# Perceptron output turned in TensorE's transposing form, and its layer norm made in four pieces with ScalarE's help

**Trace summary.** One profiled execution on the slowest core, in us unless ns is written; L12 is line 12 of the kernel. 1 busy time (PEld: TensorE's weight loads), 2 busy tenths in 40 slices (PEclk: granted clock), 3 DMA queues, 4 the chain that ended last, 5 costly groups with the idle time before them and its releaser, 6 DMA issues.

```text
span 947.7 us, 24324 instructions
## 1 busy us (share of the span) xinstructions
PE 848.4 (90%) x8837; PEld 534.8 (56%) x8837; DVE 683.1 (72%) x1624; ACT 307.9 (32%) x715; POOL 72.1 (8%) x139
## 2 busy tenths in 40 slices
PE   2367888888887889999999999999999999999997
PEld 1157777777777465455455554554555545555554
DVE  7859999999994476667667766666667666676664
ACT  1565767677675633111111122111101211111111
POOL 2212212122210200000000000000000000000000
PEclk9988999999999567999999999999999999999999
DMA  4443545454451300000000000000000000000001
GB/s 115 128 119 122 169 127 169 137 157 152 141 167 40 64 1 3 0 2 1 1 1 1 1 1 1 1 1 1 1 1 1 1 1 1 1 1 1 1 6 29
DMA packets 29861, 44.25 MB, mean 47 GB/s; under 512 B 15875, under 2 KB 16031, under 8 KB 29798
## 3 DMA queue, kind: packets, MB, share of 16 engines
q1 hardware_dynamic: 22200, 39.88, 13.3%
q0 software_dynamic: 4224, 1.90, 1.5%
q10 hardware_dynamic: 3374, 1.63, 0.7%
HBM read 41.26 MB, written 2.12 MB: 46 GB/s over the span
## 4 chain that ended last, share of the span: by engine, by line
PE 60%; DVE 1%; ACT 1%; issue 1%
PE ps L1338 52%; PE ps L1321 4%; PE ps L1356 3%; PE ps L1024 1%; DVE sum L1534 1%; ACT other L1457 0%; ACT hN L1444 0%; ACT bB L1444 0%; DVE ua L1594 0%; DVE ua L1572 0%; DVE hc L1597 0%; ACT hTp L1432 0%
## 5 line engine op out<-in xcount | busy, mean ns | idle before, releaser
L1338 PE MATMUL ps<-C,vs 125*128 125x500 f16 (+1 forms) x2625 | 515.8, 352 | 0.0
L1338 PEld LDWEIGHTS ps<-C,vs 125*128 125x128 f16 x2625 | 240.0, 98 | 239.1 <-issue 1.6
L1457 ACT ACTIVATE other<-ps 64x250 f32<-64x250 f32 (+1 forms) x195 | 71.4, 366 | 428.5 <-PE ps L1338 427.4
L688 DVE TENSOR_TENSOR hot<-digits,iotas 128x2560 f16<-128x2560 f16 x125 | 185.0, 1482 | 8.8 <-PE ps L757 7.1
L1534 DVE TENSOR_TENSOR sum<-ps,other 64x250 f32<-64x250 f32 (+1 forms) x195 | 78.9, 405 | 124.7 <-ACT other L1457 122.8
L757 PE MATMUL ps<-hot 128*128 128x125 f16 x1250 | 98.5, 225 | 36.6 <-DVE hot L688 29.4
L808 ACT ACTIVATE C<-ps 125x625 f32 (+1 forms) x125 | 89.9, 719 | 66.4 <-PE ps L757 65.0
L757 PEld LDWEIGHTS ps<-hot 128*128 128x128 f16 x1250 | 78.8, 100 | 49.2 <-issue 24.5
L536 ACT ACTIVATE C<-ps 125x500 f32 (+3 forms) x175 | 88.7, 540 | 16.6 <-PE ps L516 16.2
L510 PE MATMUL ps<-hs,C 125*128 125x129 f16 x625 | 71.3, 225 | 15.3 <-ACT stageh L543 15.3
L1572 DVE TENSOR_TENSOR ua<-ps,gv 125x256 f32<-125x256 f32 (+1 forms) x105 | 41.2, 392 | 36.5 <-PE ps L1356 36.1
(11 more groups left out here) (188 smaller groups left out, 618.7 us busy)
## 6 DMA issues: line engine op xcount, KB each, us to landing
fx<-in_edge_attr_dram SPq DMA_DIRECT2D x50, 352.0 KB, 3.6
fx<-in_edge_attr_dram SPq DMA_DIRECT2D x25, 384.0 KB, 3.8
fx<-in_edge_attr_dram SPq DMA_DIRECT2D x25, 320.0 KB, 3.6
dk<-in_dst_dram POOLq DMA_DIRECT2D x50, 5.5 KB, 3.3
xa<-in_x_dram ACTq DMA_DIRECT2D x1, 781.2 KB
h_dram<-xca SPq DMA_DIRECT2D x1, 781.2 KB
hin<-h_dram SPq DMA_DIRECT2D x1, 781.2 KB
hc<-in_x_dram SPq DMA_DIRECT2D x1, 781.2 KB
```

The costliest lines, as they stand in the source:

```text
L688: return nc.vector.tensor_tensor(nc_to, digit.unsqueeze(3).broadcast_to([P, blocks, 2, P, HALF]), both_iotas.unsqueeze(1).broadcast_to([P, ...
L1338: last = nc.tensor.matmul(ps[:, at:at + kn * T], source[:, k * 2 * D:(k + 1) * 2 * D], b.C[:, k * s.NP + k0 * T:k * s.NP + (k0 + kn) * T], ...
L1457: last = nc.scalar.activation(other[n % 2][to_row:to_row + D, 0:w], ps[row:row + D, at + k * T:at + k * T + w], ACT.Copy)
```

**Starting point.**

| what | value |
|---|---|
| time, median of three | 950.18 us |
| the profiled execution: its own time, its span | 949.4 us, 947.7 us |
| busy share of the span: TensorE, VectorE, ScalarE | 90%, 72%, 32% |
| chain that ended last: TensorE's share, of it line 1338 | 60%, 52% |
| turning of the perceptron's output, line 1136, matmuls | 50, busy 10.4 us |
| TensorE's granted clock, mean of the run | 0.963 |

**Computes.**

```python
h = jnp.maximum(_layernorm(x, axis=-1), 0.0)
x = x + _L0_gnn_ref(h, edge_attr_64, src, dst, ...)   # mean over edges, 64 -> 128 -> 64, batch norms
h = jnp.maximum(_layernorm(x, axis=-1), 0.0)          # the "second layer norm"
x = x + _L1_gnn_ref(h, edge_index, W1, b1, W2, b2, W3, b3)   # three Chebyshev convolutions, K = 6

def _layernorm(x, axis=-1, eps=1e-05):
    m = jnp.mean(x, axis=axis, keepdims=True)
    v = jnp.var(x, axis=axis, keepdims=True)
    return (x - m) / jnp.sqrt(v + eps)

# end of _L0_gnn_ref
h = jax.nn.relu(_batchnorm(h @ W1 + b1, gamma1, beta1))
h = jax.nn.relu(_batchnorm(h @ W2 + b2, gamma2, beta2))
```

**Modification.** The matmuls that turn the perceptron's output carry `is_transpose=True`. The layer norm behind them is made in four pieces of two chunks (8, 8, 8 and 1 tiles) instead of two of 12 and 13. VectorE makes means, centred values, squares, variances and the reciprocal of the root; its product with that reciprocal and its maximum with zero are gone, and ScalarE makes both in one activation per tile (25 in all) with the reciprocal as a scale for each partition. The reciprocal of piece p comes behind the variances of piece p + 1, and so do ScalarE's activations of piece p behind the root of piece p + 1.

```diff
-    halves = ((0, NCH // 2), (NCH // 2, NCH))
+    pieces = [(c, min(c + 2, NCH)) for c in range(0, NCH, 2)]
+    rstd_c = sem("rstd_c")
...
# TensorE
                     last = nc.tensor.matmul(ps[0:T, at:at + D], b.hT[:, (k0 + k) * T:(k0 + k + 1) * T],
-                                            b.identf[0:D, 0:D], start=True, stop=True)
+                                            b.identf[0:D, 0:D], start=True, stop=True, is_transpose=True)
...
# ScalarE
-            for turn, (c0, c1) in enumerate(halves):
-                layernorm_root(nc, act, s, b, b.stc, var_c, std_c, tiles_of(c0, c1), turn)
+
+            def rectify(piece):
+
+                act.wait_ge(rstd_c, piece + 1)
+                for i in range(*tiles_of(*pieces[piece])):
+                    cols = slice(i * D, (i + 1) * D)
+                    nc.scalar.activation(b.hN[:, cols], b.xcc[:, cols], ACT.Relu, scale=b.stc[:, 3 * G + i:3 * G + i + 1])
+
+            for piece, (c0, c1) in enumerate(pieces):
+                layernorm_root(nc, act, s, b, b.stc, var_c, std_c, tiles_of(c0, c1), piece)
+                if piece:
+                    rectify(piece - 1)
+            rectify(len(pieces) - 1)
...
# VectorE
-            for turn, (c0, c1) in enumerate(halves):
+
+            def root_inverse(piece):
+
+                i0, i1 = tiles_of(*pieces[piece])
+                dve.wait_ge(std_c, piece + 1)
+                nc.vector.reciprocal(b.stc[:, 3 * G + i0:3 * G + i1], b.stc[:, 2 * G + i0:2 * G + i1]).then_inc(rstd_c, 1)
+
+            for piece, (c0, c1) in enumerate(pieces):
                 for n in range(c0, c1):
                     k0, kn = s.chunks[n]
                     dve.wait_ge(a2_turned, n + 1)
                     xj = b.hc[:, k0 * D:(k0 + kn) * D]
                     link(nc.vector.tensor_tensor(xj, xj, ps[0:T, (n % TURNS) * BANK:(n % TURNS) * BANK + kn * D], ALU.add))
                     dve.sem_inc(a2_used, 1)
-                layernorm(nc, dve, chain, s, b.hc, b.xcc, b.sqc, b.stc, b.hN, var_c, std_c, tiles_of(c0, c1), turn)
+                i0, i1 = tiles_of(c0, c1)
+                x, c, sq = (a[:, i0 * D:i1 * D] for a in (b.hc, b.xcc, b.sqc))
+                mean, var = (b.stc[:, k * G + i0:k * G + i1] for k in range(2))
+                link(nc.vector.tensor_reduce(mean, tiles3(x, D), AX.X, ALU.add))
+                link(nc.vector.tensor_scalar(mean, mean, 1.0 / D, None, ALU.mult))
+                link(nc.vector.tensor_tensor(tiles3(c, D), tiles3(x, D), wide(mean, D), ALU.subtract))
+                link(nc.vector.tensor_tensor(sq, c, c, ALU.mult))
+                nc.vector.tensor_reduce(var, tiles3(sq, D), AX.X, ALU.add).then_inc(var_c, 1)
+                if piece:
+                    root_inverse(piece - 1)
+            root_inverse(len(pieces) - 1)
```

More of the change, by code:

```diff
@@ L200, in wide @@
     return ap.unsqueeze(2).broadcast_to([ap.shape[0], ap.shape[1], n])
[L203 to L221, removed]
 def layernorm_root(nc, act, s, b, st, variance_ready, std_ready, tiles=None, turn=0):
```

**Outcome.** The kernel needs nearly the same time, 0.39% less.

The kernel takes 946.75 us after the change (median of ten runs, 945.25 to 948.26) against 950.55 us before (ten runs, 948.94 to 951.45): ratio 0.9961, 95% interval 0.9952 to 0.9970, faster by 0.39%. The profiled execution took 946.22 us, its span is 944.4 us (before 949.4 and 947.7). Every ratio is to executions of the kernel before that were taken beside the kernel named. Of all executions one, of the variant with the last step on VectorE, took 4500.3 us; it counts in that median and not in that ratio.

A forecast was written before the change was run, and what follows sets the result against it. VectorE's first norm half was taken to set the Chebyshev phase's start through TensorE's degree count. With ScalarE last after the change, the phase starts some 4.6 us earlier and the rest follows: 945.6 us, range 943.0 to 948.8.

The forecast's parts named there:

- the last turning: TensorE, ahead of the degree count: last turned chunk, waiting for chunk 3's add, to end near 345.2 us.
- chunk 3's add: VectorE, layer norm: add behind two adds and one short piece, to end near 344.4 us; before at 349.43.
- the count's new end: TensorE, ahead of the Chebyshev phase: degree count to end near 354.3 us, 5.5 us earlier.
- the forecast of faster by over 0.2%: Whole kernel: chance 0.82 of faster by over 0.2%, 0.11 within 0.2%, 0.07 slower.
- The term that was off: ScalarE at the border: ends last, near 355.2 us; with 0.3 us the phase starts near 355.5, some 4.6 earlier.
- ScalarE's last nine activations: ScalarE, end of the layer norm: nine tiles at 0.13 to 0.22 us each, behind a root, until about 355.2 us.
- the rise about as far into the phase as before: TensorE's clock, Chebyshev phase: rise 9 us in; some microseconds off moves the sum by up to half of that.
- The risk that the prediction named: TensorE pausing between count and phase: rise off by 16 us, 8 us lost against 4.6 won, 953.6 us; slower 0.07.

The follow-up runs named there:

- the kernel with ScalarE's tail cut short: Whole change without the norm's last step for the third piece's eight tiles, one early wide activation in their place; output not the reference's; 945.68 us, ratio 0.9961.

**Why the prediction was right, and where one term was off.**

**The main cause.** The Chebyshev phase starts 3.64 us earlier (356.44 in place of 360.08) and takes 0.31 us more, by TensorE's clock, so it ends 3.33 us earlier. That is the whole of the 3.3 us between the spans of the two profiled executions (947.7 and 944.4); the medians differ by 3.8. Before, a chain of VectorE and TensorE held the phase's start: the layer norm of 12 tiles, then VectorE's add of chunk 3 (a chunk is four tiles), which frees the PSUM bank for the last turning of the perceptron's output, then TensorE's degree count, 325 one-column matmuls that take some 9 us, behind that.

After the change the count starts 7.27 us behind the first turning matmul, in place of 12.89. With the transposing form put into the kernel before and nothing else, it started at 10.44, and with the whole change but the old two pieces of 12 and 13 tiles at 8.12. So in the profiles the form makes 2.45 of the 5.62 us, the new order, in which VectorE adds chunk 3 ahead of the first piece's reciprocal, 2.32, and the first piece of eight tiles 0.85; the first share is rough, as TensorE's clock fell 0.67 us behind the first turning matmul before and 1.33 in the run with the form alone. That the product and the maximum went to ScalarE is not what moved the count: with both back on VectorE, but behind chunk 3's add, it started at 7.26.

Three variants of the whole change show that this is the path and that the earlier count is not enough by itself; what follows is against the whole change. With the last turning alone put off until chunk 5's add, so that the count ran 4 us later, the phase started 1.71 us later and the kernel took 948.96 us. With the count left early but the last step back on VectorE, VectorE ended last, the phase started 1.89 us later and the kernel took 949.55 us. With the old two pieces, ScalarE's 25 activations ended last, the phase started 1.53 us later, and the kernel took 949.16 us. Of the last two neither can be told from the 950.2 us that the kernel before took beside them. In all three the phase itself also took 0.6 to 1.1 us longer in the profile, as the clock rose later in it. So the count has to come early and the norm has to end early, and each of these edits makes a different engine end last.

**What held.** The prediction named the count, and chunk 3's add ahead of it, as what set the phase's start before, and put the count's new end near 354.3 us; it was 353.93. It expected ScalarE to be the last after the change, 0.3 us ahead of the phase; it was, by 0.29. It expected chunk 3's add to end near 344.4 and the last turning near 345.2; they ended at 344.19 and 345.10. The time, 946.75 us, lies in the range of 943.0 to 948.8, and the forecast of faster by over 0.2% came true at 0.39%.

**The term that was off.** ScalarE's end was put near 355.2 us, and with it the phase's start near 355.5; they came at 356.15 and 356.44, so that 3.64 us were won at the border and not 4.6. ScalarE's last nine activations were priced at 0.13 to 0.22 us each, from a copy of the same shape that was busy for 0.22 us and begun 0.12 us behind the one before it. That copy reads PSUM and takes no scale; the nine read SBUF and take a scale from a tile, and they took 2.24 us, 0.25 each, and 25 of them in a row took 6.06. Which of these differences makes them slower no run shows. They also started late: the reciprocal for the eight tiles of their piece was made by 353.20, but ScalarE was still at the eight activations of the piece before, until 353.81. By the prediction's sum the nine would have begun near 353.7 (VectorE's end at 353.4 and a root of 0.3 us); they began at 353.91, so of the 0.95 us some 0.2 is the later start and the rest their price. In a kernel that leaves eight of these nine activations out, the phase started 1.58 us earlier, which shows that ScalarE's tail held it and not the count, which ended at the same place.

**The clock.** TensorE ran at its lower level (1.2 GHz, granted 0.50) from the turning until some way into the phase, before the change and after it. The prediction expected the rise about as far into the phase as before, 9 us. It came 9.64 us into it and cost 0.3 us, the rest of the shortfall in the profile. That it came so close was in part luck. The low stretch, from the clock's fall in the turning to its rise, lasted 27.3 us after the change and 30.7 before, and nothing in the prediction foresaw the difference. With 30.7 the rise would have come 13.0 us into the phase, by the 0.48 us that each microsecond costs (last section) an estimated 1.6 us more.

In all eight profiles of this kernel and its variants the low stretch had one of these two lengths: 27.3 us in the four whose phase began 17.09 to 19.65 us behind the first turning matmul, 30.7 in the four whose phase began 20.20 to 22.33 behind it. Each kernel was profiled once, and what decides between the two is left open.

The risk that the prediction named, a pause of TensorE at the border that puts the rise off by 16 us, for which it named no row, did not show: with the count put off TensorE waited 0.32 us at the border and the clock rose 11.91 us into the phase, the latest of the eight; with the whole change it waited 2.52 us and the clock rose at 9.64. So the pause's length does not order the rise. Elsewhere in the trace before, behind a pause of 4.04 us, the clock did stay low through 18.5 us of further work (309.69 to 328.16), but nothing shows that the pause was the cause. The Trainium skill, page "TensorE: Matmul & The Clock Gate", section "What's actually happening", calls the number of matmuls ahead of the rise run-variable and says "don't fit to a specific cold count". The runs agree in that the mean granted clock differed between executions of one kernel, from 0.961 to 0.965 in the ten after the change.

**The form.** Alone, the transposing form brought the phase's start forward by 2.68 us in the profile and the time from 950.22 to 948.45 us, 1.77 us by the medians. In the whole change, leaving it out moved the start by 0.40 us in the profile and the time to 947.52 us, about 1.1 us by the medians, each against the kernel before beside it. Two things differ. In the kernel before three chunks had to be turned ahead of the first norm; with the short pieces only two. And without the form the turning is exposed to the clock: the second chunk was added 3.08 us behind the first turning matmul where the clock fell after 0.67 us, and 2.28 behind it, in the whole change without the form, where the clock fell after 1.52. With the form and the short pieces the norm began 2.45 to 2.46 us behind it in four profiles in which the clock fell after 0.53 to 1.57 us. The Trainium skill, page "Perfetto Trace Analysis", section "Transposes", advises a transpose over a standard matmul for such work; the trace agrees: 25 matmuls in place of 50, busy 5.4 us in place of 10.4, and the first two adds 0.57 us apart (339.08 and 339.65) in place of 1.58 (339.25 and 340.83).

**What to carry to other kernels.**

At a border that every engine must reach, write down each engine's end, and price an edit by the latest of them after it, not by the engine that was last before. An operation that frees another engine goes ahead of work that only the border needs: adding chunk 3 before the first piece's last step brought the count 2.3 us forward here. Work moved to an idle engine in many small instructions has to be priced by a row of the same kind, with its start-to-start time, and by when that engine is free. A gain ahead of a stretch at low clock is only kept in full if the clock's rise moves along with it.

**What the runs showed of the hardware.**

A ScalarE activation of 125 x 64 with a scale from a tile was busy for 0.33 us and came every 0.24 us in a row (eight in 2.00 us), twice the 0.12 us between two copies of that shape from PSUM in the next phase, while one activation over 125 x 512 without such a scale, in the kernel with ScalarE's tail cut short, took 0.61 us: eight narrow ones with a scale cost over three times one wide one without.

The Chebyshev phase's length followed the clock's rise closely: with the rise from 8.98 us into it (584.91 us) to 11.91 us (586.32 us) it took 1.41 us longer for 2.93 us more at the lower level, that is 0.48 us for each. Six profiles in between lie within 0.1 us of that line. In each profile the clock had been low for 27.3 or for 30.7 us when it rose; which of the two a kernel gets is left open, and no edit was made to steer it.
